# The order of six product groups within an attention slot of a fused transformer block

## The edit

TensorE's slot becomes scores of the next slot, q/k of slot s+3, v, output product of slot s-2, value product of slot s-1, transposes of slot s. The other engines follow: ScalarE saves the transposes of s-1 first, takes the first exponentials, then copies v and q/k (and a lane, in four slots of a block), and only then takes the second exponentials; VectorE normalises the second half of the probabilities a slot later, and the steps of a lane's norm move on by one slot. The last products of a block run among the first feed-forward units, and the seed of v ahead of a block's slots falls away, as slot 1 makes it.

```diff
@@ ScalarE @@
                 def save_v(g, s):
-                    act.wait_ge(v_done, (SL - 1) * g + s + 2)
-                    act.activation(v_at[(s // 2 + 1) % 2][:, s % 2, :], bank[5][:, 0:2 * P], ACT.Copy).then_inc(v_ready, 1)
+                    act.wait_ge(v_done, (SL - 1) * g + s + 1)
+                    act.activation(v_at[(s + 1) // 2 % 2][:, (s + 1) % 2, :], bank[5][:, 0:2 * P], ACT.Copy).then_inc(v_ready, 1)
...
-                    if turns_busy(s):
-                        save_pT(g, s, 0)
-                    save_pT(g, s, 1)
+                    if s:
+                        if turns_busy(s):
+                            save_pT(g, s - 1, 0)
+                        save_pT(g, s - 1, 1)
                     if s + 1 < SL:
                         exps(g, s + 1, 0)
-                    if s + 2 < SL:
+                    if 0 < s < SL - 1:
                         save_v(g, s)
-                    if s + 1 < SL:
-                        exps(g, s + 1, 1)
+                    if s + 3 < SL:
+                        save_qk(g, s + 3)
                     if q and j == 4:
                         lane_hi(6 * g + 2 + q, lane_of(q - 1), 6 + lane_of(q - 1))
                     if s == 2:
                         lane_hi(6 * g + 2, 1, 7)
-                    if g and s in (6, 7):
-                        turned_x3(g - 1, s - 6, 7)
-                    if s + 3 < SL:
-                        save_qk(g, s + 3)
+                    if s + 1 < SL:
+                        act.wait_ge(probs_ready, 2 * (SL * g + s) + 2)
+                        exps(g, s + 1, 1)
...
-                    o_hi(g, s)
+                    if s:
+                        o_hi(g, s - 1)
@@ TensorE @@
+                def value_product(g, s, latest):
+                    N = SL * g + s
+                    pe.wait_ge(pT_saved, 2 * N + 2)
+                    pe.wait_ge(v_ready, (SL - 1) * g + 1 + latest)
+                    weigh(s)
...
-                    pe.wait_ge(probs_ready, 2 * N + 2)
...
-                    turn_probs(N)
...
-                    if 0 < s < SL - 2:
-                        pe.wait_ge(o_ready, N)
-                        m = s // 2 + 1
...
-                        proj_v(m, s % 2, 5, 0).then_inc(v_done, 1)
                     if s + 3 < SL:
                         pe.wait_ge(qk_ready, N + 3)
...
                         proj_qk(g, s + 3)
+                    if 0 < s < SL - 1:
+                        pe.wait_ge(o_ready, N - 1)
+                        m = (s + 1) // 2
...
+                        proj_v(m, (s + 1) % 2, 5, 0).then_inc(v_done, 1)
...
+                    if s > 1:
+                        attend_out(g, s - 2)
                     if s:
-                        attend_out(g, s - 1)
-                    pe.wait_ge(pT_saved, 2 * N + 2)
-                    pe.wait_ge(v_ready, (SL - 1) * g + min(s, SL - 3) + 2)
-                    weigh(s)
+                        value_product(g, s - 1, min(s, SL - 2))
+                    pe.wait_ge(probs_ready, 2 * N + 2)
+                    turn_probs(N)
...
@@ TensorE, feed-forward @@
                         if u == 3:
+                            attend_out(g, SL - 2)
+                            value_product(g, SL - 1, SL - 2)
+                        if u == 4:
                             attend_out(g, SL - 1)
@@ VectorE @@
                         negmax(N + 1, 0)
-                    if not turns_busy(s):
-                        save_pT(N)
+                        negmax(N + 1, 1)
+                    if s and not turns_busy(s):
+                        save_pT(N - 1)
+                    if q and j in (3, 4):
+                        turn_step(g, q - 1, j)
+                    if s:
+                        normalise(N, 1)
                     if s + 1 < SL:
-                        negmax(N + 1, 1)
                         normalise(N + 1, 0)
-                        normalise(N + 1, 1)
...
-                    o_lo(N)
+                    if s:
+                        o_lo(N - 1)
```

More of the change, by code:

```diff
@@ L1092, in slot @@
                         lane_hi(6 * g + 2, 1, 7)
-                    if g and s in (6, 7):
-                        turned_x3(g - 1, s - 6, 7)
-                    if s + 3 < SL:
-                        save_qk(g, s + 3)
+                    if s + 1 < SL:
+                        act.wait_ge(probs_ready, 2 * (SL * g + s) + 2)
+                        exps(g, s + 1, 1)
+                    if g and s in (7, 8):
+                        turned_x3(g - 1, s - 7, 7)
                     if g < G - 1:
@@ L1133, in feed_forward @@
                 def feed_forward(g, more):
+                    save_pT(g, SL - 1, 1)
                     for u in range(3, UNITS):
                         gelu_of(g, u)
+                        if u == 3:
+                            o_hi(g, SL - 1)
                         if u == UNITS - 1 and more:
@@ L1138, in feed_forward @@
                         gated_hi_of(g, u)
-                        if u == 5:
+                        if u == 6:
                             lane_hi(6 * g + 6, 1, 7)
@@ L1318, in slot @@
                         scores(g, s + 1)
-                    pe.wait_ge(probs_ready, 2 * N + 2)
-                    if s == 0:
-                        pe.wait_ge(v_ready, (SL - 1) * g + 1)
-                    turn_probs(N)
[L1323 to L1332, removed]
-                    if 0 < s < SL - 2:
-                        pe.wait_ge(o_ready, N)
-                        m = s // 2 + 1
-                        if m == HP:
-                            pe.wait_ge(ctx_cut, DK * (g + 1))
-                        proj_v(m, s % 2, 5, 0).then_inc(v_done, 1)
                     if s + 3 < SL:
@@ L1343, in slot @@
                         proj_qk(g, s + 3)
+                    if 0 < s < SL - 1:
+                        pe.wait_ge(o_ready, N - 1)
+                        m = (s + 1) // 2
+                        if m == HP:
+                            pe.wait_ge(ctx_cut, DK * (g + 1))
+                        proj_v(m, (s + 1) % 2, 5, 0).then_inc(v_done, 1)
                     if g < G - 1:
@@ L1360, in slot @@
                         up(g, 0)
+                    if s == SL - 2:
+                        up(g, 1)
                     if s == SL - 1:
@@ L1363, in slot @@
                         up(g, 2)
+                    if s > 1:
+                        attend_out(g, s - 2)
                     if s:
-                        attend_out(g, s - 1)
-                    pe.wait_ge(pT_saved, 2 * N + 2)
-                    pe.wait_ge(v_ready, (SL - 1) * g + min(s, SL - 3) + 2)
-                    weigh(s)
-                    if s == SL - 2:
-                        up(g, 1)
+                        value_product(g, s - 1, min(s, SL - 2))
+                    pe.wait_ge(probs_ready, 2 * N + 2)
+                    turn_probs(N)
+                    if q and j == 3:
+                        turn_normed(g, q - 1)
+                    if s == 1:
+                        turn_first(g, 1, 7)
+                    if g and s == 6:
+                        pe.wait_ge(x3_normed, g)
+                        turn_tiles(pe, ctx_nat, 0, 7).then_inc(x3_turned, 1)
                     if g and s == 7:
+                        pe.wait_ge(x3T_saved, DK * (g - 1) + 1)
+                        turn_tiles(pe, ctx_nat, 1, 7).then_inc(x3_turned, 1)
+                    if g and s == 8:
                         pe.wait_ge(x3T_saved, DK * g)
@@ L1387, in begin @@
                     pe.wait_ge(x2_scaled, 2 * g + 2)
-                    proj_v(1, 0, 5, 0).then_inc(v_done, 1)
                 def up(g, u):
@@ L1552, in turn_step @@
                     l = lane_of(q)
-                    if j == 0:
+                    if j == 1:
                         attention_added(g, q)
-                    elif j == 1:
+                    elif j == 2:
                         attention_stats(q)
-                    elif j == 2:
+                    elif j == 3:
                         attention_normed(q)
-                    elif j == 3:
+                    elif j == 4:
                         modulate(6 * g + 3 + q, 1 + q // 2, 6 + l, GB * g + l)
-                    elif j == 4:
+                    elif j == 5:
                         lane_lo(6 * g + 3 + q, l, 6 + l)
@@ L1569, in slot @@
                         negmax(N + 1, 0)
-                    if not turns_busy(s):
-                        save_pT(N)
+                        negmax(N + 1, 1)
[5 more added lines that the diff above has]
+                        normalise(N, 1)
                     if s + 1 < SL:
-                        negmax(N + 1, 1)
                         normalise(N + 1, 0)
-                        normalise(N + 1, 1)
                     if s + 3 < SL:
                         qk_lo(g, s + 3)
-                    if g and s == 8:
+                    if g and s == 9:
                         save_logits(g - 1, 7)
@@ L1586, in slot @@
```

(18 more changed lines are left out.)

## The computation

```python
def mha(xq, ctx, wq, wk, wv, wo, bo):
    q, k, v = xq @ wq, ctx @ wk, ctx @ wv          # each split into H = 16 heads of DH = 64
    scores = jnp.einsum('bhqd,bhkd->bhqk', q, k) / math.sqrt(DH)
    attn = jax.nn.softmax(scores, axis=-1)
    out = jnp.einsum('bhqk,bhkd->bhqd', attn, v)
    return out.reshape(b, sq, INNER) @ wo + bo
...
h1 = adaln(x, t, norm1_w, norm1_b)
x = mha(h1, h1, attn1...) + x
h2 = adaln(x, t, norm2_w, norm2_b)
x = mha(h2, context, attn2...) + x
h3 = adaln(x, t, norm3_w, norm3_b)
x = glu_ff(h3, ff_w1, ff_b1, ff_w2, ff_b2) + x
```

## Baseline

| | before |
|---|---|
| median time | 2545.05 us |
| profiled execution: time, span | 2549.31 us, 2547.3 us |
| busy: TensorE, its weight loads | 2392.5 us (94%), 2139.2 us (84%) |
| busy: VectorE, ScalarE, GpSimd | 1784.3, 1499.6, 511.2 us |
| TensorE busy in 1100 to 1400 us | 298.31 of 300 us |
| granted TensorE clock in 1100 to 1400 us | 1.00 |
| ScalarE copy of 128x256 (v, or a half of q/k) near 1010 us | 0.38 to 0.41 us |
| a plain run of six matmuls of 128x256 in the feed-forward, start to next start | 0.72 us |

### One profiled run, no edit

One profiled execution on the slowest core, in us unless ns is written; L12 is line 12 of the kernel. 1 busy time (PEld: TensorE's weight loads), 2 busy tenths in 40 slices (PEclk: granted clock), 3 DMA queues, 4 the chain that ended last, 5 costly groups with the idle time before them and its releaser, 6 DMA issues. The chain is left out here.

```text
span 2547.3 us, 50871 instructions
## 1 busy us (share of the span) xinstructions
PE 2392.5 (94%) x19638; PEld 2139.2 (84%) x19638; DVE 1784.3 (70%) x4774; ACT 1499.6 (59%) x4485; POOL 511.2 (20%) x467
## 2 busy tenths in 40 slices
PE   8879999999999999999999999999999925899997
PEld 6668888889888988898898889888988925899997
DVE  5578787677777777777787777777777676455552
ACT  3456676676667666766666676667667500344442
POOL 5330112012001200110120012001200100556653
PEclk9879999999999999999999999999999955899998
DMA  8833244224322532343244225323532410333331
GB/s 272 278 100 108 84 131 146 97 84 158 126 85 90 174 117 84 109 141 125 84 151 134 89 85 174 117 84 96 162 100 92 133 50 17 114 95 109 99 77 21
DMA packets 124844, 292.50 MB, mean 115 GB/s; under 512 B 11238, under 2 KB 65722, under 8 KB 124602
## 3 DMA queue, kind: packets, MB, share of 16 engines
q1 hardware_dynamic: 116924, 278.76, 33.7%
q0 software_dynamic: 7680, 10.49, 2.4%
HBM read 262.96 MB, written 26.25 MB: 114 GB/s over the span
## 5 line engine op out<-in xcount | busy, mean ns | idle before, releaser
L1061 ACT ACTIVATE arena<-bank,nmx 128x256 f32<-128x256 f32 x1024 | 480.8, 486 | 30.4 <-DVE nmx L1503 27.4
L1067 ACT ACTIVATE arena<-bank 128x512 f32<-128x512 f32 x464 | 255.2, 596 | 284.1 <-PE bank L1282 282.4
L1252 PE MATMUL bank<-parts 128*128 128x256 f32 x3072 | 411.5, 284 | 2.5 <-DVE parts L1498 2.5
L1252 PEld LDWEIGHTS bank<-parts 128*128 128x128 f32 x3072 | 387.2, 192 | 3.9 <-DVE parts L1498 2.9
L1503 DVE TENSOR_REDUCE nmx<-bank 128x2 f32<-128x512 f32 x512 | 330.7, 681 | 29.0 <-PE bank L1273 27.2
L1512 DVE TENSOR_SCALAR arena<-arena,rrec 128x256 f32<-128x256 f32 x1024 | 324.9, 360 | 17.9
L1290 PE MATMUL bank<-arena 128*64 128x256 f32 x2048 | 277.5, 392 | 8.5 <-ACT arena L1072 4.7
L920 POOL TENSOR_SCALAR veps<-aggr 128x2 f32<-128x2 f32 (+1 forms) x56 | 13.4, 239 | 1350.1 <-DVE aggr L1469 1127.8
L1282 PE MATMUL bank<-ident,arena 128*128 128x128 f32 x2048 | 280.6, 280 | 1.6 <-DVE arena L1512 1.6
L1273 PEld LDWEIGHTS bank<-parts 64*128 64x128 f32 x3072 | 197.7, 186 | 91.9 <-issue 84.6
L1508 DVE RECIPROCAL rrec<-rsum 128x2 f32<-128x2 f32 x512 | 84.7, 165 | 249.9 <-ACT arena L1061 249.0
(11 more groups left out here) (282 smaller groups left out, 3680.7 us busy)
## 6 DMA issues: line engine op xcount, KB each, us to landing
parts<-cut_tiles SPq DMA_DIRECT2D x384, 512.0 KB, 3.4
cut_tiles<-parts SPq DMA_DIRECT2D x24, 512.0 KB, 5.6
attn<-in_L_ffn_wd_dram SPq DMA_DIRECT2D x8, 1024.0 KB, 5.6
attn<-in_L_ffn_wg_dram SPq DMA_DIRECT2D x7, 1024.0 KB, 5.0
attn<-in_L_ffn_wu_dram SPq DMA_DIRECT2D x7, 1024.0 KB, 9.5
xg<-in_x_dram SPq DMA_DIRECT2D x12, 512.0 KB, 6.2
ctx_nat<-in_ctx_dram SPq DMA_DIRECT2D x12, 512.0 KB, 4.6
out_dram<-z SPq DMA_DIRECT2D x8, 512.0 KB, 5.0
```

Of the source, the lines that this page charges most:

```text
L1061: last = act.activation(probs[N % 2][u][:, t, :], bank[u][:, t * S:(t + 1) * S], ACT.Exp, bias=nmx[:, u, t:t + 1], accum_out=rsum[:, u, t: ...
L1067: act.activation(pT[u][:, :, :], bank[2 + u][:, :].rearrange("p (k q) -> p k q", k=BT), ACT.Copy).then_inc(pT_saved, 1)
L1252: last = pe.matmul(b[:, w * S:(w + 1) * S], tile[i][:, w, k, :], src[j][:, k, cols], start=(k == 0 and n == 0), stop=(k == DK - 1 and n == 2))
```

## On the chip

New time over old: 1.0411, so slower.

The changed kernel takes 2651.19 us (2649.0 to 2652.26) against 2544.6 us before: 1.0411 times as long, 95% interval 1.0395 to 1.0427. The forecast was 2527 us and faster.

The account below looks back on a forecast made before the run. TensorE was taken to bound the attention slots. Gains of 19 to 26 us plus 8, less 13, made about 18 us, the feed-forward seam left open: 2527 us, range 2503 to 2548.

Parts of the forecast that it names:

- only TensorE's own sequence, or what makes it wait, moves the end: Attention slots: TensorE is busy over 99% of the time between 200 and 2000 us, so it bounds them.
- the first fp32r group after an fp32 one: TensorE's slot: switching back costs 0.08 us, twice a slot before, once after; 0.08 to 0.11 us saved, 19 to 26 us.
- a matter of neighbours: Scores take 0.91 us against 0.72 for six steps; their change of neighbours may give some hundredths more.
- the value product's 8.5 us of waits: Waits mostly for the copy of v at a block's first slot and end; should go, plus 8 us.
- the lane copy ahead of the second exponentials: ScalarE, four slots a block: a 0.64 us copy overruns the next scores by about 0.4 us, 13 us lost.
- the exponentials ready at 5.45 us of a slot: ScalarE: v done at 3.2 us, then copies 0.4 and 0.85, exponentials 0.95; next scores at 5.7 us.
- the feed-forward seam: Where the slots meet the feed-forward: a little more lost or gained, with no size given.
- Its way to slower: Chain from v through copies to exponentials 0.3 us longer: 232 slots wait 0.15 us, 35 us, near 2562 us; slower overall 0.19.

## Afterwards

### Why the prediction was wrong

The kernel became slower, 2651.19 us and not 2527, for two reasons. The larger, about 58 of the 106.6 us, is the new order of TensorE's groups, which has one more change of tile shape a slot on an engine that is busy all the time: a slot without any wait went from 5.81 to 6.01 us. The other, about 47 us, is new waits of TensorE, mostly at the two ends of a block, with a slow stretch of its clock behind the longest. The value product uses the array as 128x64 and the scores as 64x128; all other groups use it as 128x128. Before, value product and scores touched. The change put the transposes between them. The cases, each as a plain slot from start to start in its own trace (the last two rows are one group moved in the changed kernel and one moved in the kernel before):

| order of a slot (S scores, T transposes, Q q/k, O output, W value product) | narrow and full groups touch | shape changes | fp32/fp32r changes | slot |
|---|---|---|---|---|
| S T v Q O W (before) | 2 times | 3 | 4 | 5.81 us |
| S Q v O W T (changed) | 4 | 4 | 2 | 6.01 us |
| S Q v O T W | 2 | 3 | 2 | 5.86 us |
| S T v Q W O | 4 | 4 | 4 | 5.99 us |

The number of changes between fp32 and fp32r does not order these times, the number of changes of shape does: one more costs 0.15 us among the orders with two changes of format, and 0.18 us among those with four. The 0.05 us between 5.81 and 5.86 show that it also matters which groups meet. With the output product alone moved between value product and scores in the kernel before, and no more waiting than before (9.3 against 10.0 us), the kernel took 2580.87 us against 2546.92 us: the parting costs 34 us in time by itself. In the changed kernel the order took 7.2 us more a block, with the waits that could be told apart taken out, about 58 us over eight; 0.20 us in 232 slots is 46 of them.

The Trainium skill, TensorEngine Tiling (Array Packing), Key Properties, says that changing the tiling mode, not just the tile, drains TensorE. The traces agree in that a change costs time, 0.15 to 0.19 us a slot for one change more. A drain has no row of its own, but the weight loads fit it: with the output product moved behind the value product, TensorE's weight-load side stood idle 84.6 us ahead of the output product's loads between 170 and 2005 us, against 3.4 us before. Whether the change from 128x64 straight to 64x128 costs as much as one over a full group was not parted: the value product takes 1.01 us whether scores or transposes follow.

Point by point:

- The prediction said that only TensorE's own sequence, or what makes it wait, moves the end. Right.
- It said that the first fp32r group after an fp32 one costs 0.08 us more, paid twice a slot before and once after, so that 19 to 26 us would come back. For v that was right: it went from 0.79 to 0.72 us, some 16 us over 232 slots. The step failed in what it left out. It saw that the scores take 0.91 us against the 0.72 of six steps, and took that for a matter of neighbours that could only give something back. The scores stayed at 0.91 in every order, also with an fp32r group ahead of them, and the groups beside the narrow ones grew: the transposes from 0.85 to 1.02, q/k from 1.43 to 1.53. That is +0.27 against -0.07, so the term had the wrong sign: a loss of 0.20 us a slot, not a gain of 0.08 to 0.11.
- It said that the value product's 8.5 us of waits would go. They did not: 11.0 us after, at a block's second slot and at its end.
- It priced the lane copy ahead of the second exponentials at 13 us. That loss did not come. It had the exponentials ready at 5.45 us of a slot (its own terms add up to 5.40) and 0.4 us late with a lane copy. The trace has the last one end about 5.1 us after the start of a plain slot and 5.6 us with a lane copy, both ahead of the next scores: the copies of v and q/k take 0.8 us from start to start and not 1.25. The scores' wait for the exponentials is 7.0 us in all, once a block at its second slot. In two of four slots with a lane copy some 0.17 us went, 3 us in all, but to q/k, which started only when VectorE had made the lane's low part.
- It left the feed-forward seam at "a little more lost or gained". That was the second failed step. The norm steps of the last lane were moved later on VectorE, and TensorE waited 2.4 us at unit 8 in seven of the eight blocks, 18.0 us in all with the last. Behind six of the seven the clock fell to 0.50, and the next groups took some 1.5 us more, so that one unit took 2.72 us in place of 1.54. With the low part of that lane made sooner, alone, the kernel took 2630.69 us, 20.5 us less. With VectorE's norm steps also put behind the second normalise of the probabilities it took 2622.67 us.
- Its way to slower was a chain through ScalarE's copies, 0.3 us longer than estimated, that would delay all slots by 0.15 us and end near 2562 us. By its own 5.45 and 5.7 us such a chain would have cost 0.05 us a slot. That the slots did grow by 0.20 us is luck for this rival: the chain was shorter than estimated, and the plain slots show no wait.

The two causes add up to 105 of the 106.6 us. Two moves on VectorE took away 28.5 us of the waits, and 76 us over the kernel before remained, of which about 58 are the order. The rest of the waits, 3.2 us a block, were not taken away one by one. No run took the order's cost away in time: with the transposes put back ahead of the value product the slot fell to 5.86 us, but new waits made the kernel slower.

### What to carry to other kernels

On a TensorE that never idles, price the seams between groups, from start to next start, and not the groups alone: list for each seam the tile shapes on both sides, and try the orders in which groups of narrow tiles touch. When a slot's order is moved by a step, follow each dependent step at the block's ends too, since a wait there may also bring the lower clock, as six of seven waits of 2.4 us did here. A kernel whose engines are tuned to one order gives back as waits what a better order saves: two kernels with the transposes put back ahead of the value product needed 3 to 4 us a block less on TensorE, waits aside, than the changed one and still ran later, at 2735.91 and 2688.07 us.

### What the hardware showed unexpectedly

- Parting the 128x64 and 64x128 groups by a full-width one cost 0.18 to 0.19 us a slot of 5.81 where an fp32r group (output product or q/k) went between, and 0.15 us of 6.01 where it was the fp32 transposes.
- The price appears on the full-width groups: the transposes take 1.02 us ahead of the scores and 0.85 behind them, q/k takes 1.53 behind the scores and 1.62 between two narrow groups against 1.43, the output product 0.91 between two narrow groups against 0.81 ahead of one. Scores (0.91) and value product (1.01) are the same in every plain slot.
- The step from fp32 to fp32r is real but smaller: v takes 0.79 us after the transposes and 0.72 us after q/k.
- At a granted clock of 1.00 before it, an idle of 2.4 us was followed by a clock of 0.50 in six of seven blocks of the changed kernel, and in four of seven with VectorE's norm steps moved; after an idle of 1.19 us at the same place all seven ran on at full speed.
